# Down's weight tiles landed and turned in place, and the last tiles' LoRA product moved ahead of P4

**Profile.** One profiled execution on the slowest core, in us unless ns is written; L12 is line 12 of the kernel. 1 busy time (PEld: TensorE's weight loads), 2 busy tenths in 40 slices (PEclk: granted clock), 3 DMA queues, 4 the chain that ended last, 5 costly groups with the idle time before them and its releaser, 6 DMA issues.

```text
span 1677.1 us, 20890 instructions
## 1 busy us (share of the span) xinstructions
PE 1587.3 (95%) x6820; PEld 1284.7 (77%) x6820; DVE 1074.4 (64%) x1045; ACT 602.5 (36%) x1043; POOL 968.8 (58%) x679
## 2 busy tenths in 40 slices
PE   6999999999998999999999898899998998899998
PEld 4878888888886788788888776687786886678886
DVE  5777677666767866776666746474646546865443
ACT  3744444444437444444444322122222323331100
POOL 5577767666664676677667774566565742541110
PEclk9999999999998999999999999999999999999999
DMA  8334544433443345345334863425334241113322
GB/s 164 88 111 129 162 123 125 160 98 107 135 138 98 105 128 160 110 123 165 106 99 99 294 167 105 78 94 125 95 109 118 93 119 46 44 29 78 79 44 59
DMA packets 290799, 189.02 MB, mean 113 GB/s; under 512 B 164676, under 2 KB 252740, under 8 KB 290372
## 3 DMA queue, kind: packets, MB, share of 16 engines
q1 hardware_dynamic: 229344, 123.70, 29.2%
q10 hardware_dynamic: 61220, 63.98, 11.5%
q0 software_dynamic: 128, 0.00, 0.0%
HBM read 132.55 MB, written 56.46 MB: 113 GB/s over the span
## 4 chain that ended last, share of the span: by engine, by line
PE 47%; DVE 6%; DMA 5%; issue 4%; POOL 3%; SPq 2%; ACT 1%; ACTq 1%; DVEq 0%; POOLq 0%
PE ps L2418 47%; DMA raw<-in_L_cond_W_down_dram 2%; POOL W L2203 2%; SPq L1467 2%; DVE s L689 1%; POOL moving L2293 1%; DMA Ad_raw<-ad_scratch 1%; DMA act_scratch<-c21buf 1%; DVE turned_w L1029 1%; DVE s L682 0%; DMA moves_scratch<-t_move 0%; DMA landed<-moves_scratch 0%; SPq L1506 0%; DVE acc L1109 0%; ACTq L1746 0%
## 5 line engine op out<-in xcount | busy, mean ns | idle before, releaser
L2418 PE MATMUL ps<-X_T,W 128*128 128x512 f32 x1944 | 464.0, 394 | 15.6 <-DVE vbuf L829 9.7
L2418 PEld LDWEIGHTS ps<-X_T,W 128*128 128x128 f32 x1944 | 367.0, 190 | 101.2 <-DVE vbuf L829 17.7
L2418 PE MATMUL ps<-X_B,W 128*128 128x512 f32 x1728 | 418.1, 392 | 13.8 <-ACT X_B L1708 12.8
L2418 PEld LDWEIGHTS ps<-X_B,W 128*128 128x128 f32 x1728 | 326.0, 189 | 83.6 <-issue 14.2
L2203 POOL TENSOR_TENSOR W<-s,W 128x512 fp32r<-128x512 f32 x156 | 223.5, 1437 | 73.1 <-ACT W L1679 69.3
L2293 POOL TENSOR_TENSOR moving<-landed,moving 128x1024 fp32r<-128x1024 f32 x70 | 171.4, 2460 | 140.4 <-ACT moving L1935 140.4
L1109 DVE TENSOR_TENSOR acc<-acc,ps 128x1024 f32<-128x1024 f32 x140 | 167.4, 1212 | 114.8 <-PE ps L2418 114.7
L2418 PE MATMUL ps<-moving,Ws_S 128*128 128x512 f32 x960 | 223.7, 393 | 10.3 <-DVE acc L1109 8.5
L2418 PEld LDWEIGHTS ps<-moving,Ws_S 128*128 128x128 f32 x960 | 181.2, 189 | 51.1 <-POOL Ws_S L2300 9.1
L2203 POOL TENSOR_TENSOR W<-TG,W 128x512 fp32r<-128x512 f32 x88 | 130.2, 1481 | 130.5 <-ACT W L1679 130.4
L1679 ACT ACTIVATE W<-s 128x512 fp32r<-128x512 f32 x156 | 98.3, 632 | 238.1 <-PE ps L2418 211.2
(11 more groups left out here) (167 smaller groups left out, 1985.4 us busy)
## 6 DMA issues: line engine op xcount, KB each, us to landing
raw<-in_L_cond_W_gate_dram SPq DMA_DIRECT2D x164, 128.0 KB, 3.0
raw<-in_L_cond_W_up_dram SPq DMA_DIRECT2D x164, 128.0 KB, 3.1
landed<-moves_scratch SPq DMA_DIRECT2D x40, 512.0 KB, 4.6
moves_scratch<-t_move ACTq DMA_DIRECT2D x60, 256.0 KB, 3.2
landed<-act_scratch SPq DMA_DIRECT2D x30, 512.0 KB, 4.9
raw<-in_x_dram SPq DMA_DIRECT2D x104, 128.0 KB, 2.8
raw<-in_L_cond_W_down_dram SPq DMA_DIRECT2D x88, 128.0 KB, 3.3
act_scratch<-c21buf ACTq DMA_DIRECT2D x42, 256.0 KB, 2.4
```

The lines of the kernel that those rows point to most:

```text
L2418: return nc.tensor.matmul(dst, stationary, moving, start=start, stop=stop, skip_group_check=True)
```

**Starting point.**

| what | value |
| --- | --- |
| time, median of 3 runs | 1677.76 us (1675.54 to 1680.76) |
| profiled execution, time and span | 1678.83 us, span 1677.1 us |
| TensorE matmuls busy | 1587.3 us (95%), 6820 |
| TensorE weight loads busy | 1284.7 us (77%) |
| VectorE busy | 1074.4 us (64%) |
| GpSimd busy | 968.8 us (58%) |
| ScalarE busy | 602.5 us (36%) |
| mean granted TensorE clock | 0.98 |

**Computes.**

```python
def lora_add(base, inp, A, B):
    Ab = A[layer_idx][lora_indices]
    Bb = B[layer_idx][lora_indices]
    t = jnp.einsum('bri,bni->bnr', Ab, inp)
    return base + jnp.einsum('bor,bnr->bno', Bb, t) * SCALE
gate = lora_add(jnp.einsum('bnh,fh->bnf', x, W_gate), x, A_gate, B_gate)
up = lora_add(jnp.einsum('bnh,fh->bnf', x, W_up), x, A_up, B_up)
act = jax.nn.silu(gate) * up
down = lora_add(jnp.einsum('bnf,hf->bnh', act, W_down), act, A_down, B_down)
...
x = x + down
base = jnp.einsum('bsi,oi->bso', x, weight) + bias
low = jnp.einsum('bsi,bri->bsr', x, a_sel)
delta = jnp.einsum('bsr,bor->bso', low, b_sel)
x = x + base + scale[:, None, None] * delta
```

**Patch.** Down's weight tiles no longer pass through the raw ring: each lands in its place in turned_w as soon as the place is free, and VectorE transposes it there, source and destination being the same. A block's four tiles are issued together; those of block 0 are issued behind the up tiles of units 16 and 18 of the second half of gate and up and turned in units 16 to 19, and the first weight sums and splits of down move into the last full unit. In units 3 to 19 of each half of gate and up, the next unit's sum S3 is formed after v's sums instead of ahead of them. The gather of the LoRA A rows of down moves from the start of the second half to later in it, and their first load waits for other buffers. In the last block the LoRA product of each half of the tokens moves: the first between t and P4 of down's last step, the second right behind P4, with the loads, splits and sums that they need moved ahead; PSUM pairs are dealt out anew. The products and sums computed are the same.

```diff
-                if h == 1 and u == FULL - 1:
-                    order += [("D", 0, 0), ("D", 0, 1)]
-                if h == 1 and u == FULL:
-                    order += [("D", 1, 0), ("D", 1, 1)]
-            order += [("D", p, e) for p in range(2, BLOCKS) for e in range(2)]
+            order += [("D", LAST, e) for e in range(2)]
...
+        DOWN_UNITS = [16, 17, 18, 19]
...
-        B_OPEN += [(bb, "t", 0)] + [(bb, k, 0) for k in range(6)] + [(bb, "t", 1)]
-        B_OPEN += [(bb, k, 0) for k in range(6, KT)] + [(bb, k, 1) for k in range(KT)]
-        B_CLOSE += [(bb, "t", 0)] + [(bb, k, 0) for k in range(5)] + [(bb, "t", 1)]
-        B_CLOSE += [(bb, k, 0) for k in range(5, KT)] + [(bb, k, 1) for k in range(KT)]
-        pe_b = Order("pe_b", B_CLOSE)
-        b_added = Order("b_added", B_CLOSE)
-        pair_of = {s: n % 4 for n, s in enumerate(B_OPEN)}
-        before_in_pair = {s: B_OPEN[n - 4] if n >= 4 else None for n, s in enumerate(B_OPEN)}
+        B_OPEN += [(bb, "t", pr) for pr in range(2)] + [(bb, k, pr) for pr in range(2) for k in range(KT)]
+        pe_b = Order("pe_b", B_OPEN)
+        b_added = Order("b_added", B_OPEN)
+        pair_of = {s: (1, 0)[n] if n < 2 else (1, 2, 3, 0)[(n - 2) % 4] for n, s in enumerate(B_OPEN)}
+        before_in_pair = {s: ([None] + [e for e in B_OPEN[:n] if pair_of[e] == pair_of[s]])[-1]
+                          for n, s in enumerate(B_OPEN)}
...
-                    sums(U + 1, (1, 2, 3))
+                    sums(U + 1, (1, 2))
                 else:
                     sums_half_tile(U + 1)
                 add_v(U)
                 if u in SPILL_UNITS:
                     turn_x(("y", h, SPILL_UNITS.index(u)))
                 if u + 1 < FULL:
-                    sums(U + 1, (4,))
+                    sums(U + 1, (3, 4))
+                if h == 1 and u in DOWN_UNITS:
+                    turn_weights(("D", *divmod(DOWN_UNITS.index(u), 2)))
...
-                    turn_weights(("D", 0, 0))
-                    turn_weights(("D", 0, 1))
-                add_c12(U)
+                    for j in range(2):
+                        sum_weights(0, "S1", j)
...
-                src = take(item)
-                if b == 0:
-                    eng.wait_ge(spilled, 4 * 16)
-                else:
-                    eng.wait_ge(ws_lo.sem, ws_lo.after((b - 1, "A22", 1)))
-                V.transpose(turned_w[:, j, e, :, :].rearrange("p q x -> p (q x)"), src[:, :]
-                            ).then_inc(w_turned.up(item), 1)
+                eng.wait_ge(down_full[j][e], 16 * NQ * (b + 1))
+                one = turned_w[:, j, e, :, :].rearrange("p q x -> p (q x)")
+                V.transpose(one, one).then_inc(w_turned.up(item), 1)
...
+                        if (b, tp, name) == LAST_STEP[:3]:
+                            td_first(0)
+                            add_down(B_OPEN[0])
+                            td_mask(0)
+                            add_step(b, tp, name, (0,))
+                            bd_low(1)
+                            td_low(0, 0)
+                            td_low(0, 1)
+                            add_step(b, tp, name, (1,))
+                            td_first(1)
+                            add_down(B_OPEN[1])
+                            break
                         add_step(b, tp, name)
                         if name == "P2":
+                            if (b, tp) == LAST_STEP[:2]:
+                                bd_low(0)
                             add_t(b, tp)
...
+                            turn_item(("D", LAST, 1))
                             turn_ad(LAST)
                         elif (tp, n) == (1, 3):
-                            turn_item(("D", LAST, 1))
-                        elif (tp, n) == (1, 5):
                             turn_item(("Bd", 0))
-                        elif (tp, n) == (1, 6):
+                        elif (tp, n) == (1, 4):
+                            turn_item(("Bd", 1))
                             last_low(0)
-                            td_first(0)
-                            td_first(1)
-                            turn_item(("Bd", 1))
-                            bd_low(0)
-                            bd_low(1)
+                            last_low(1)
...
+                if bb == LAST:
+                    buf, filled = slot(item)
+                else:
+                    b, j = divmod(bb, 2)
+                    if b == 0:
+                        sp.wait_ge(spilled, 4 * 16)
+                    else:
+                        sp.wait_ge(ws_lo.sem, ws_lo.after((b - 1, "A22", 1)))
+                    buf, filled = turned_w[:, j, e, :, :].rearrange("p q x -> p (q x)"), down_full[j][e]
...
-                    wait_turned(sp, ("D", 1, 1))
+                    for item in RAW_GATE_UP[1:]:
+                        wait_turned(sp, item)
...
-                sp.wait_ge(pe_s.sem, pe_s.after((SEVENS - 1, 1, "P7", 1)))
+                sp.wait_ge(pe_s.sem, pe_s.after((SEVENS - 1, 1, "P3", 1)))
...
-                some(3, 5)
+                some(0, 5)
                 load_ad(0)
                 load_ad(1)
-                load_moving(6)
-                load_down(("D", 2, 0))
-                some(7, 12)
-                load_down(("D", 2, 1))
-                load_down(("D", 3, 0))
-                load_down(("D", 3, 1))
+                some(6, 8)
+                for p in (2, 3):
+                    for e in range(2):
+                        load_down(("D", p, e))
+                some(9, 12)
                 for b in range(SEVENS - 1):
                     g, p = 14 * b, 2 * b + 2
                     if b > 0:
-                        load_down(("D", p, 0))
-                        load_down(("D", p, 1))
-                        load_moving(g + 7)
-                        load_down(("D", p + 1, 0))
-                        load_down(("D", p + 1, 1))
-                        some(g + 8, g + 12)
+                        for j in range(2):
+                            for e in range(2):
+                                load_down(("D", p + j, e))
+                        some(g + 7, g + 12)
...
+                    for p in range(2):
+                        if item[1] == UNITS + DOWN_UNITS[2 * p]:
+                            for e in range(2):
+                                load_down(("D", p, e))
...
-                    if item == ("Ag", 1, 1):
-                        gather_ad()
                 elif kind == "b":
                     load_b(item)
+                    if item == ("b", 1, 3):
+                        gather_ad()
...
+                        weights_both(0, "A11")
...
+                        elif n < 2:
+                            item_high(("D", LAST, n))
                         elif n == 2:
-                            item_high(("D", LAST, 0))
-                        elif n == 3:
                             full_high(0)
                             ad_high(LAST)
+                        elif n == 3:
+                            full_high(1)
                         elif n == 4:
-                            item_high(("D", LAST, 1))
-                            full_high(1)
+                            last_high(0)
+                            last_high(1)
+                        elif n == 5:
+                            bd_high(0)
...
+                            if (b, tp) == LAST_T[:2]:
+                                t_down(B_OPEN[0])
+                if b == SEVENS - 1:
+                    t_down(B_OPEN[1])
```

More of the change, by code:

```diff
@@ L124, in build @@
         act_last = at("act_last", 106496, [P, HALVES * T], F32R)
-        last_landed = at("last_landed", 180224, [HC, HALVES * T])
+        last_landed = at("last_landed", 172032, [HC, HALVES * T])
         Wd = at("Wd", 131072, [P, 2, 2, KT, P], F32R)
-        TURNED = {("D", LAST, 0): 155648, ("D", LAST, 1): 155648, ("Bd", 0): 172032, ("Bd", 1): 176128,
+        TURNED = {("D", LAST, 0): 155648, ("D", LAST, 1): 155648, ("Bd", 0): 155648, ("Bd", 1): 180224,
                   ("Bd", 2): 155648, ("Bd", 3): 151552, ("Wo", 0): 155648, ("Al",): 151552, ("Wo", 1): 155648,
@@ L130, in build @@
                   ("Wo", 7): 155648}
-        turned = {o: at(f"turned{j}", o, [P, 1024]) for j, o in enumerate((151552, 155648, 172032, 176128))}
+        turned = {o: at(f"turned{j}", o, [P, 1024]) for j, o in enumerate((151552, 155648, 180224))}
         Ad = at("Ad", 209664, [P, 2, 4, 2, Q], F32R)
@@ L352, in build @@
             j = n % RAW
-            if n >= raw_at["D", 2, 0]:
+            if n >= raw_at["D", LAST, 0]:
                 j = max(n - raw_at["Wo", 0], 0) % RAW
@@ L359, in build @@
             holder[j] = item
+        RAW_GATE_UP = [[i for n, i in enumerate(RAW_ORDER[:raw_at["D", LAST, 0]]) if raw_slot[n] == j][-1]
+                       for j in range(RAW)]
+        DOWN_UNITS = [16, 17, 18, 19]
         x_turned = Order("x_turned", [("x", 0, n) for n in range(8)] +
@@ L441, in build @@
```

(118 more changed lines are left out.)

**After the run.** Faster: a run takes 3.3% less time than it did.

The changed kernel takes 1623.05 us (1619.09 to 1625.69) beside 1678.72 us for the kernel before: a ratio of 0.9668, interval 0.9642 to 0.9694. The profiled execution took 1623.45 us, with a span of 1621.7 us; TensorE is busy 1571.4 us of it (97%), at a mean granted clock of 0.99.

The account below looks back on a forecast made before the run. TensorE, busy 95% of the span, bounds the kernel; only its gaps and the slower clock after them can be won. 29 + 8 + 5 + 12 = 54 us off 1677.8 us gives 1624 us, range 1607 to 1645 us.

Parts of the forecast that it names:

- Boundaries of down's blocks: Where down passes between blocks: weight loads landing in place follow one another, winning back 29 of 34 us; 5 stay.
- v's sum and S3: In gate and up: v's sum no longer waits behind S3, 0.5 us in 19 units; 8 us counted of 9.7.
- Entry into down: At down's start: first weights land some units earlier, winning 5 of 7 us lost.
- Last tiles: In the last block: the chain product, sums, mask, Td starts under P4, winning 12 of 21 us.
- The way to the other side (1687 us): S3's later sum costs TensorE 34 us, queued tile loads delay activations in every block, 29 us stay; slower: chance 0.03.

**Why the prediction was right, and which of its terms missed.**

The forecast was 1624 us against 1623.05 us measured (1678.72 us before). The main cause is the overlap of the weight loads at the boundaries of down's blocks: 25 of some 55 us. The direction and this mechanism held. That the total came out within 1 us is luck, as the terms' errors cancelled: gate and up gave 13 us more than forecast, the other three places 12 us less.

**Boundaries of down's blocks (forecast 29 us, measured 25): the main cause.** The forecast's mechanism held. Before, one buffer took every weight tile, so each load began only after the turn of the tile before it. VectorE, which works in order, waited 5.64 and 3.67 us for transfers at one boundary; its sums came late and TensorE waited for them, 27.7 us in seven waits over the span. Landing in place lets four loads follow one another: at that boundary VectorE waits 5.28, 0 and 0.83 us before the first three turns, and TensorE's waits for these sums are 1.6 us. With the tiles still landing in place but loaded one by one at three of the four boundaries, the kernel took 1645.47 us and TensorE waited 20.7 us for the sums again. That is nearly all of the 24 us gained there: the loads' overlap is the cause, not the place in which a tile lands or is turned.

The forecast left 5 us at the boundaries, mostly at the first, where activations load behind sixteen weight issues. The place held, the size did not: the first boundary gained only 1.0 us and still takes 51.3 us, where the other three take 41.8 to 42.6. TensorE stood 7.1 us there for those activations. With three activation loads put ahead of the tiles that stretch took 4.7 us less.

**v's sum and S3 (forecast 8 us, measured about 16).** In gate and up, VectorE formed the weight sum S3 ahead of the sums called v, on which TensorE waits. The step that failed is the price. The forecast took the idle time that the profile lists for these waits, 9.7 us in 19 waits, but the list counts from the shown end of a matmul, 0.39 us after its start, while the next is due 0.225 us after that start. One wait listed at 0.55 us moved the next start by 0.71 us, and the twelve matmuls behind it lost 0.13 us more. Priced so from the starts, the 19 waits are 15.4 us. With S3 put back alone the kernel took 1638.43 us (ratio 0.9762 beside the changed kernel's 0.9668), 16 us more. The Trainium skill, Perfetto Trace Analysis, section Tensor Engine Instruction (MATMUL, LD_WEIGHTS), says that TensorE's end times are estimated by the profiler and not observed; the starts here agree: the next one is due 0.225 us after a start, before the shown end at 0.39 us.

**The gather of the LoRA A rows (forecast nothing, measured 8.1 us).** The sum had no term for it. Before, eight transfers of these rows, issued over 5.28 us, stood in SyncE's queue ahead of the gate tile that the second half's first unit needs; VectorE waited 8.57 us for that tile, and the stretch of TensorE's work at the start of the half took 41.73 us. With the gather later, the stretch takes 33.60 us. With the gather alone put back it took 41.71 us, with an 8.35 us wait for that tile (the whole kernel took 1628.6 us, a difference too small for its interval to show). TensorE lost the time in five waits for small tiles of the LoRA product, 5.7 us in all, and at a slower clock behind them; none of them names the transfer, so a sum built on TensorE's longest waits overlooked it.

**Entry into down (forecast 5 us, measured 2.8).** The forecast had the first weights land some units earlier. They were ready, and the wait of 4.10 us ahead of down's first product went. The step that failed is that most of the loss came from them: a wait of 3.86 us for the split of a later weight sum took its place. VectorE stood 8.62 us for a store of activations with that sum behind it, and ScalarE then issued loads for 2.39 us ahead of the split. This is read from the trace alone; no run undid it.

**Last tiles (forecast 12 us, measured 6.3).** The forecast counted on the first half of the LoRA chain running under P4, the last product of down's full tiles. It did, and the 3.41 us wait for Td, the chain's result, went. Two things stood against the rest. The splits moved ahead delayed the last P2, the step before P4, by 3.04 us: ScalarE stood 8.15 us for the 21st tile's activations with P2's split behind them. With that tile's split put back behind P2's, the wait turned into one of 3.27 us for VectorE's sum, and only 0.8 us were gained, so VectorE's order holds TensorE there too. And the second half's mask products took 2.8 us each instead of 0.64 while GpSimd split the output layer's input, and TensorE waited 3.3 us behind them. With those splits held until Td was written, the products took 0.64 us each and the kernel 1616.97 us (ratio 0.9627). The Trainium skill, SBUF — State Buffer, section SBUF: two separate sides, says that a VectorE operation with two SBUF inputs and a GpSimd operation that reads SBUF take a shared port pair as an exclusive lock. The trace agrees: the mask, with two inputs in SBUF, stretched to 2.8 us, while a sum with one input in PSUM beside the same splits stayed at 1.20 us.

**The way to the other side (1687 us) did not come.** It had S3's later sum delay its split and cost TensorE 1 us in each unit, and the queued tiles hold back the activations in every block. S3's later split cost TensorE nothing that shows: its waits for GpSimd's weight splits in gate and up are 4.4 us in both traces, and TensorE stood for activations behind the queued tiles at the first boundary only.

The measured sum, from the starts of the same matmuls, is 25.0 + 21.4 + 2.8 + 6.3 = 55.5 us, the difference of the two profiled spans (55.4 us) but for rounding. Gate and up's 21.4 us are 8.1 from the gather and about 16 from v, less some 3 us that the profiled execution lost in the first half of gate and up; why it lost them is open.

**What to carry to other kernels.**

Where an in-order engine waits for a transfer before each of several steps, look at what releases the transfer: if it is the step before, separate landing places are worth the whole chain, while loads ahead of them in the same queue set what comes late next. Price a wait of TensorE from the starts of its matmuls, and look in the waits of the other engines as well for a delay that reaches TensorE in pieces. Before work is moved under another stage, count what the engine that does it already has there.

**What the hardware showed that was not expected.**

VectorE's product of two SBUF operands of 32x512 elements took 0.64 us (1.27 us for two) with GpSimd idle and 2.8 us beside GpSimd's 128x1024 splits, each 2.4 to 3.1 us long; holding the splits brought it back to 0.64 us. At the entry into down (920 to 940 us) the DMA share was 1.03 at 373 GB/s, and the mean granted clock 0.84. TensorE stood there for 3.86 us up to 935.37 us; from 935 to 940 us the granted clock was 0.50, the lower of its two levels (1.2 GHz), and from 940 to 945 us 0.96.
